# An earlier place for the last batch's weighing run in the last step's TensorE order

## What was changed

On TensorE, the weighing run of batch 7 moves ahead of batch 5's state products and of group 3's second turn, `turn_y(4)` moves ahead of group 3's gate products and of batch 6's state products, and the state products of batch 7 move behind `turn2(4)`, with two clock fillers of 512 columns ahead of that turn in place of four. On ScalarE, the copy of batch 7's weighed values and the tanh of batch 5's gates move ahead of group 3's modulation. VectorE's and GpSimd's lists stay as they are.

```diff
             exp(B - 1, 3)
             exp(B - 1, 4)
+            copy_y(B - 1)
+            gate_act(5)
             modulate2(3)
-            gate_act(5)
-            copy_y(B - 1)
             gate_act(6)
             modulate2(4)
             gate_act(7)
...
                 scores(b, 4)
                 keep_clock_late(256)
-                finish_gates(5)
-                turn2(3)
                 weigh(b, 0, range(UNITS))
                 weigh(b, 1, range(UNITS))
                 weigh(b, 2, range(UNITS))
                 weigh(b, 3, range(UNITS)).then_inc(S["pv_done"], 1)
+                finish_gates(5)
+                turn2(3)
+                turn_y(4)
                 gate_biases(3)
                 gate_inputs(3)
                 keep_clock_late(256)
-                turn_y(4)
                 finish_gates(6)
                 for _ in range(4):
                     keep_clock_late(512)
                 gate_biases(4)
                 output_inputs(2)
-                gate_state(7, False)
-                for _ in range(4):
+                for _ in range(2):
                     keep_clock(psB[:, 1], 512)
                 turn2(4)
+                gate_state(7, False)
                 gate_inputs(4, True).then_inc(S["g_made"], 1)
                 output_inputs(3)
```

## What the kernel has to compute

```python
h = _layernorm(x) * (1 + ca) + sa
c_kv = h @ W_dkv.T;  q = h @ W_dq.T @ W_uq.T            # per head latent scores
attn = softmax(where(causal, q_lat @ c_kv.T / sqrt(hs), -inf))
x = x + ga * (attn @ c_kv projected by v_eff)
h = _layernorm(x) * (1 + cb) + sb                        # [8 steps, 512, 128]
def step(c, xt):
    ft = sigmoid(xt @ wf.T + c @ uf.T + bf)
    it = sigmoid(xt @ wi.T + c @ ui.T + bi)
    gt = tanh(xt @ wc.T + c @ uc.T + bc)
    return ft * c + it * gt
x = x + gb * tanh(h @ wo.T + c_final @ uo.T + bo)
```

## Baseline

| | |
|---|---|
| time, median of 3 | 142.1 us (141.94 to 142.37) |
| the profiled execution's own time | 142.78 us |
| its span on the slowest core (core 5) | 140.9 us |
| spans of the 8 cores | 137.4 to 140.9 us |
| PE, PEld, DVE, ACT, POOL busy | 85%, 66%, 60%, 43%, 35% |
| chain that ended last | PE 63%, DVE 21%, DMA 5%, issue 4%, ACT 4% |
| PEclk, last slices of 3.5 us | 0.9, 0.8, 0.5, 0.5 (digits 9, 8, 5, 5, the first read as "90% or more") |

### One profiled run, no edit

The page is one execution under the profiler, slowest core; times in us unless marked ns, Lnnn a source line. Parts: engine busy times, 40 slices in busy tenths (PEclk is TensorE's granted clock), DMA queues, the critical chain, the costliest instruction groups (busy, mean ns, idle before and its releaser), DMA issues.

```text
span 140.9 us, 3274 instructions; the slowest of 8 cores (137.4 to 140.9 us)
## 1 busy us (share of the span) xinstructions
PE 119.8 (85%) x1212; PEld 93.6 (66%) x1212; DVE 84.4 (60%) x337; ACT 60.8 (43%) x132; POOL 50.0 (35%) x47
## 2 busy tenths in 40 slices
PE   7569886899687998998996799999899979897880
PEld 2147463777455685796795499688687869785640
DVE  6638459229797878946948653959836260637023
ACT  2101344143237487568465374543455554520121
POOL 8491553945828383943850600500100010001000
PEclk9999999869999999996899599999999999999855
DMA  4994049838785662846342703450000000000002
GB/s 99 192 320 154 2 155 205 277 125 208 231 214 203 166 182 103 184 155 137 88 147 65 167 27 128 122 111 0 1 6 0 12 0 0 5 0 0 5 0 77
DMA packets 8145, 15.04 MB, mean 107 GB/s; under 512 B 896, under 2 KB 1600, under 8 KB 8128
## 3 DMA queue, kind: packets, MB, share of 16 engines
q1 hardware_dynamic: 7552, 13.27, 34.2%
q10 hardware_dynamic: 576, 1.55, 4.2%
HBM read 10.30 MB, written 4.46 MB: 105 GB/s over the span
## 4 chain that ended last, share of the span: by engine, by line
PE 63%; DVE 21%; DMA 5%; issue 4%; ACT 4%; POOL 0%; SPq 0%; DVEq 0%
PE psM L750 20%; PE psB L750 14%; PE psA L750 10%; PE psY L750 8%; DMA W<-w 5%; DVE psA L548 4%; PE psG L897 3%; PE psG L750 3%; PE psM L760 3%; DVE Qn L537 2%; ACT Qn L373 2%; DVE gsign L635 1%; ACT hT L351 1%; DVE uu L609 1%; DVE stat L520 1%
## 5 line engine op out<-in xcount | busy, mean ns | idle before, releaser
L548 DVE CUSTOM_DVE_ANT_0 psA<-psA,causal_a 128x256 f32<-128x256 f32 x64 | 35.6, 566 | 15.8 <-PE psA L750 15.4
L391 ACT ACTIVATE P<-psB 128x512 f32<-128x512 f32 x40 | 23.8, 597 | 20.6 <-PE psB L750 20.6
L750 PE MATMUL psA<-Kst,Qst 96*128 96x256 f32 x64 | 26.7, 446 | 5.7 <-DVE bm L548 5.7
L750 PE MATMUL psB<-Qst,Kst 98*128 98x256 f32 (+3 forms) x128 | 25.3, 311 | 0.0
L750 PEld LDWEIGHTS psB<-Qst,Kst 98*128 98x128 f32 x128 | 19.3, 197 | 3.1 <-issue 2.5
L294 POOL TENSOR_TENSOR Qst<-Qn,W 96x1024 fp32r<-96x1024 f32 x8 | 15.1, 1890 | 11.0 <-PE psB L750 9.1
L750 PEld LDWEIGHTS psA<-Kst,Qst 96*128 96x128 f32 x64 | 12.7, 204 | 8.8 <-DVE bm L548 8.0
L302 POOL TENSOR_TENSOR rstd<-varp,expo 128x1 f32<-128x1 f32 (+1 forms) x5 | 2.8, 567 | 42.0 <-DVE varp L594 42.0
L272 POOL TENSOR_TENSOR rstd<-varp,expo 128x4 f32<-128x4 f32 x8 | 8.1, 1012 | 19.2 <-DVE varp L527 19.1
L750 PE MATMUL psM<-share 128*128 128x384 bf16 (+2 forms) x46 | 13.9, 330 | 0.0
L750 PE MATMUL psY<-share 128*128 128x256 bf16 (+1 forms) x38 | 11.5, 378 | 1.0 <-POOL share L267 1.0
(11 more groups left out here) (132 smaller groups left out, 195.0 us busy)
## 6 DMA issues: line engine op xcount, KB each, us to landing
Kst<-scratch SPq DMA_DIRECT2D x24, 256.0 KB, 4.5
scratch<-Kn SPq DMA_DIRECT2D x8, 512.0 KB, 3.6
X<-xk SPq DMA_DIRECT2D x8, 256.0 KB, 5.0
W<-w ACTq DMA_DIRECT2D x1, 768.0 KB, 10.6
W<-w ACTq DMA_DIRECT2D x1, 384.0 KB, 6.3
XO<-xo SPq DMA_DIRECT2D x1, 256.0 KB, 5.5
out<-XO SPq DMA_DIRECT2D x2, 128.0 KB, 1.8
W<-w ACTq DMA_DIRECT2D x1, 199.0 KB, 4.4
```

The source lines that it names most:

```text
L391: act.activation(P[b % 2][:, i], psB[:, (B_ITEMS * b + i) % 2], ACT.Exp, scale=SCALE)\
L548: dve.tensor_tensor_reduce(o, o, causal_a[:, 512 - n:512], 1.0, LOWEST, ALU.add, ALU.max, bm[:, b % 2, i:i + 1]).then_inc(S["a_reduced"], 1)
L750: return pe.matmul(o, l, r, start=start, stop=stop)
```

## Measured

Run time went down by 2.5%.

The changed kernel takes 138.64 us (median of 6 runs, 137.96 to 139.17) against 142.22 us (6 runs, 141.2 to 142.43): a ratio of 0.9749 with a 95% interval of 0.9703 to 0.9795, 3.6 us faster. The profiled execution took 137.96 us; its slowest core, core 3, has a span of 136.2 us, the others 134.4 to 136.0. A ratio compares fast runs alone, while a median stands for all runs, and in some of the later ones the cores of one die took longer at a lower granted clock: without those the kernel before took 142.00 us beside the first four experiments and 142.87 beside the last two, where the medians of all runs are 142.29 and 143.01.

The account below looks back on a forecast made before the run. A chain across TensorE, ScalarE, VectorE and GpSimd was taken to bound the last step. 2.2 us from order and up to 0.7 from the clock gave 2.2 to 2.9, taken as 2.6: 142.1 becomes 139.5 us, range 138.6 to 140.8.

Parts of the forecast that it names:

- order bounds the last step, and not TensorE's amount of work: Last step: a chain between TensorE, ScalarE, VectorE and GpSimd sets the end; the change removes only two clock fillers.
- the weighing ahead of batch 5's gates starts batch 7's post-processing 1.4 us earlier: Weighing of batch 7 first: batch 5's gate products slip about 0.45 us, batch 7's reciprocals come 1.4 us earlier.
- batch 7's turn would be held by TensorE's own order, until 6.8 us after the exponential: Batch 7's turn on TensorE: waits for TensorE's order, fillers and biases, until about 129.4 against 131.89.
- the 2.2 us that were to be gained up to the input products: Last input products, behind 0.9 us of state products: start at about 130.45 against 132.66, 2.2 us gained.
- the six input products, 1.52 us at a granted clock of 0.50, may take about half once the gap ahead of them is gone: Last input products on TensorE: may run at full clock with the gap ahead gone, 0.7 us more gained.
- the output products and the tail stay: End of the kernel, behind the last input products: output products and tail were taken as unchanged.
- The rival, a weighing run at low clock that pushes the whole state chain out: Weighing takes twice its 1.32 us, updates of batches 5, 6 and 7 slip: 142.8 us; slower by over 0.3%: 0.04.

Follow-up runs that it names:

- the first four experiments: Turn's part alone 141.08 us; early weighing, early turn of values and ScalarE's order alone 140.07; kernel before with tail gaps filled 141.81; changed kernel without fillers 140.54.
- the last two: Kernel before with fillers in the tail's gaps and ahead of batch 5's state products, 141.58 us; changed kernel with ScalarE's old order, 140.16 us.

## Looking back

### Why the prediction was right, and what it undersized

The main cause of the 3.6 us is a shorter chain in the last step. Counted from batch 7's last exponential, the last input products of the cell start 2.59 us earlier on a core at full clock (7.44 instead of 10.03 us), and the kernel ends 2.64 us earlier (12.25 instead of 14.89). The clock most likely adds the rest, 1.0 us by difference (3.6 less 2.6): before, in the profiled execution, four of eight cores were at half clock in the stretch and ended 1.2 to 1.6 us behind the others; after, none was. An estimate from the traces agrees. The start of the last exponential varies from core to core by 1.7 to 4.2 us within a profile, whatever the order, so the time depends on which core is late as well as on which is low. Draw a start at random for each of eight cores, from the 64 in the profiles of both kernels and the six experiments; add to each a distance from start to end, drawn from the eight of one kernel's profile; take the latest, and add the 3.97 us that follow it on average. The median of such draws is 142.4 us for the kernel before, 141.3 for the same kernel with every core at full clock (14.89 us), and 138.7 for the changed one.

- **That order bounds the last step, and not TensorE's amount of work: right.** The weighing run takes 1.32 us in both kernels on a core at full clock. What changed is when it starts, 1.91 or 0.00 us behind the start of the last exponential. The change removes two fillers and makes the kernel 2.5% faster.
- **That the weighing ahead of batch 5's gates starts batch 7's post-processing 1.4 us earlier: right.** The reciprocals came 1.53 us earlier. Batch 5's gate products slipped by 0.35 us (0.45 forecast), and its update began no later. With the early weighing, the early turn of its values and ScalarE's order alone the kernel took 140.07 us, and the input products came 1.52 us earlier. It needs ScalarE's new order: with the old one and all else changed, the kernel took 140.16 us (ratio to before 0.979, against 0.9749) and the input products came 0.84 us later on seven of eight cores (the interval, 0.9728 to 0.9851, overlaps that of the whole change, so this rests on the trace), since the copy of the weighed values stood behind a modulation and a tanh and came 1.5 us later. The Trainium skill says in "Perfetto Trace Analysis", under Tensor Engine Instruction, that ScalarE, VectorE and GpSimd are strict FIFO; the trace agrees: with the old order the weighing ended at 123.12 us on one core, and the copy waited behind the modulation and the tanh until 124.69.
- **That batch 7's turn would be held by TensorE's own order, until 6.8 us after the exponential: wrong, in the favourable direction.** TensorE was done with fillers and biases early, was idle for 0.30 us, and the turn started at 6.55 us, when its rows were ready. The state products behind it then put off the input products by less than was summed: 0.89 us from turn to input products instead of 1.05, as runs of products overlap, and six state products of 0.88 us are followed after 0.72 us. So the 2.2 us that were to be gained up to the input products measured 2.59. With the turn's part of the change alone (turn ahead of the state products, two fillers fewer) the input products came 1.06 us earlier and the kernel took 141.08 us. 1.52 and 1.06 make the 2.58 of the whole.
- **That the six input products, 1.52 us at a granted clock of 0.50, may take about half once the gap ahead of them is gone: right in size, its reason not shown.** They took 0.83 us. But with the early weighing, early turn of its values and ScalarE's order alone the gap of 0.49 us right ahead of them stayed, and they took 0.88 us on all eight cores; in the kernel before, five cores had the same gap and took 0.88 us too. TensorE's wait of 1.01 us for batch 6's state, somewhat earlier, shrank as well (to 0.25 us with that part alone, to nothing with the whole change, which waits 0.30 us ahead of the turn instead), but no run closes it by itself.
- **That the output products and the tail stay: wrong.** They ran at half clock as well, and the first pair went from 1.23 to 0.71 us in the chain. That term, some 0.5 us on the slowest cores, was missing from the sum. So was the earlier fall: on one core of the profile before, the weighing itself took 2.04 us, after TensorE had waited 0.83 us for batch 4's state.
- **Why the time fell at the lower end of the range.** The forecast took 2.6 us, out of 2.2 from the order and up to 0.7 from the clock; 0.4 more came from the order and 0.5 from the output products. On core 5 before and core 3 after, the distance from exponential to end went from 16.10 to 12.24 us: 2.59 to the input products, 0.69 from there to the output products, 0.52 for the first pair and 0.06 behind it. These make 3.86 us, more than the 3.6 of the medians, as which core is late and which is low changes from one execution to the next. The measured 138.64 us lies 0.04 us inside the range of 138.6 to 140.8: that it lies inside at all is the width of the range, and luck, since the two terms that came out too small go the same way.
- **The rival, a weighing run at low clock that pushes the whole state chain out: did not occur.** It took 1.32 us on all eight cores after. It follows the scores almost at once, where there had been a gap of 0.82 us ahead of batch 5's products.

How much of the gain is clock is less firm than the 2.6 us of order. Without the fillers that keep TensorE busy ahead of batch 7's turn, the changed kernel took 140.54 us, 1.9 us more, with the turn at the same 6.55 us: there the clock is shown to matter. In the old order, fillers in the tail's gaps alone gave 141.81 us against 142.00 (ratio 0.9987, 0.9945 to 1.0028), and fillers in all its gaps 141.58 against 142.87 (0.9888, 0.9835 to 0.9941). These bracket the 1.0 us found by difference but don't fix it. The Trainium skill, in "TensorE: Matmul & The Clock Gate", under Why this matters for your kernels, ties drops of throughput in the middle of a kernel to idle gaps between bursts of matmuls; the traces agree in kind, with products of 0.83 us taking 1.49 behind a gap of 1.59 us on six of eight cores. The gaps that it warns of are longer than any here, and the measurement decides: before the change, the clock fell on the slowest core with no gap above 1.01 us from 125 us on.

### What to carry to other kernels

When a serial chain crosses several engines at the end of a kernel, look in each engine's list for work of another chain that stands ahead of a link whose inputs are ready, and move the link up in all the lists at once: with ScalarE's old order, TensorE's new one had its last input products 0.84 us later than it could. Price the stretch on a core at full clock and on one at half clock, for all products behind the change and not only for the next ones. Fillers in a gap that can't be closed can be worth much of what an order gains (1.9 us here, against 2.6 from the order), as long as they don't reach into the moment when the next link is ready.

### What the runs showed of the hardware that was not expected

- The granted clock fell behind short gaps. Before the 1.52 us input products of core 5, TensorE's longest idle stretch from 125 us on was 1.01 us; in three of the eight profiles one core ran the weighing at half clock (2.03 to 2.08 us instead of 1.32) behind a gap of 0.82 or 0.83 us, and the other seven cores had that gap without the fall. Which core is hit differs: in the same stretch of the same kernel, cores 0, 4 and 7 kept full clock to the end of their products.
- Moving work earlier can bring the low clock elsewhere: with the turn's part alone (and two fillers fewer), the input products took 0.83 us on all cores but the four output products 2.07 or 2.08 us on all eight, where before it was three cores, and a fourth in part.
- A filler is not free at half clock: with ScalarE's old order, on the one core where the clock had fallen, four of 512 columns took 1.82 instead of 1.03 us, and with the other products ahead of it they held a turn for 1.0 us whose rows were ready.
